# Attention scores as pairs of 64-row matmuls, early copies out of PSUM, K transposed by DMA, and biases folded into the weights

**Trace summary.** The page is one execution under the profiler, slowest core; times in us unless marked ns, Lnnn a source line. Parts: engine busy times, 40 slices in busy tenths (PEclk is TensorE's granted clock), DMA queues, the critical chain, the costliest instruction groups (busy, mean ns, idle before and its releaser), DMA issues.

```text
span 999.2 us, 25861 instructions; the slowest of 8 cores (995.1 to 999.2 us)
## 1 busy us (share of the span) xinstructions
PE 876.0 (88%) x7744; PEld 445.8 (45%) x7744; DVE 521.5 (52%) x1199; ACT 648.2 (65%) x713; POOL 503.6 (50%) x883
## 2 busy tenths in 40 slices
PE   1369888999999999999998998999999999998862
PEld 1124443445445554555553444444445555554430
DVE  4338666555555445434557777555655444433222
ACT  2024255567687888988973345767777788998940
POOL 9356676455644545344366686556544544332211
PEclk9879899999999999999999999999999999999996
DMA  9953433233323323231234443343234232120111
GB/s 188 165 93 75 96 94 90 69 80 78 80 78 84 65 55 75 65 65 44 65 65 93 119 86 102 81 95 86 69 66 80 65 60 49 33 54 12 44 32 31
DMA packets 149890, 75.64 MB, mean 76 GB/s; under 512 B 136640, under 2 KB 139872, under 8 KB 149760
## 3 DMA queue, kind: packets, MB, share of 16 engines
q1 hardware_dynamic: 144912, 67.79, 29.3%
q0 software_dynamic: 4848, 6.21, 4.3%
HBM read 29.85 MB, written 16.78 MB: 47 GB/s over the span
## 4 chain that ended last, share of the span: by engine, by line
PE 66%; DVE 8%; issue 8%; DMA 6%; POOL 6%; ACT 4%; DVEq 1%; POOLq 0%; SPq 0%; ACTq 0%
PE s_ps L613 18%; PE dn_ps L542 11%; PE dn_ps L561 11%; PE dn_ps L592 10%; PE dn_ps L631 10%; ACT e_s L832 4%; DMA xt_s<-xb 3%; PE dn_ps L539 2%; DVE x1f L766 1%; PE dn_ps L558 1%; PE dn_ps L589 1%; DMA xf<-x 1%; DMA x1t<-x1b 1%; DVE st L754 1%; DVE st L774 1%
## 5 line engine op out<-in xcount | busy, mean ns | idle before, releaser
L832 ACT ACTIVATE e_s<-s_ps,cbias 128x1024 bf16<-128x1024 f32 (+1 forms) x576 | 592.8, 1064 | 225.3 <-PE s_ps L613 212.4
L613 PE MATMUL s_ps<-qt_s,kt_s 128*128 128x512 bf16 x1088 | 325.2, 379 | 25.4 <-ACT e_s L832 20.7
L631 PEld LDWEIGHTS dn_ps<-v_s,e_s 128*128 128x128 bf16 x4328 | 188.9, 98 | 131.6 <-issue 47.4
L631 PE MATMUL dn_ps<-v_s,e_s 128*128 128x65 bf16 x4328 | 208.2, 193 | 14.6 <-POOL e_s L902 7.6
L542 PE MATMUL dn_ps<-wqkv_s,xt_s 128*128 128x512 bf16 x712 | 209.8, 385 | 0.0
L613 PEld LDWEIGHTS s_ps<-qt_s,kt_s 128*128 128x128 bf16 x1088 | 84.1, 97 | 131.4 <-issue 102.3
L561 PE MATMUL dn_ps<-wffn_s,x1t 128*128 128x512 bf16 x504 | 135.9, 395 | 0.0
L902 POOL TENSOR_SCALAR_AFFINE_SELECT e_s<-e_s 128x512 bf16<-128x512 bf16 x128 | 82.0, 641 | 90.8 <-ACT e_s L832 90.8
L592 PE MATMUL dn_ps<-wo_s,ctxt 128*128 128x512 bf16 x480 | 118.8, 383 | 0.0
L702 DVE BATCH_NORM_STATS2 st<-dn_ps 128x6 f32<-128x512 f32 x63 | 44.0, 698 | 140.3 <-PE dn_ps L561 140.1
L895 POOL TENSOR_TENSOR rot<-pa,pb 128x256 bf16<-128x256 f32 (+1 forms) x96 | 70.3, 733 | 45.0 <-DVE pb L694 43.3
(11 more groups left out here) (105 smaller groups left out, 816.0 us busy)
## 6 DMA issues: line engine op xcount, KB each, us to landing
xf<-x SPq DMA_DIRECT2D x32, 512.0 KB, 3.8
y<-x1f SPq DMA_DIRECT2D x32, 512.0 KB, 2.6
wqkv_s<-wqkv POOLq DMA_DIRECT2D x6, 512.0 KB, 26.5
wo_s<-wo POOLq DMA_DIRECT2D x2, 1024.0 KB, 38.7
xt_s<-xb SPq DMA_TRANSPOSE x32, 3.2
qt_s<-rot SPq DMA_TRANSPOSE x32, 3.1
ctxt<-ctxs SPq DMA_TRANSPOSE x32, 3.1
x1t<-x1b SPq DMA_TRANSPOSE x32, 3.1
```

Source lines behind the costliest of these rows:

```text
L613: mm = t.matmul(ps[:, o + 512 * n:o + 512 * n + 512], ktv[:, j, kv_slot(g, blk)], qt[g % QT_BUFS][:, 4 * H * 128:(4 * H + 4) * 128], start ...
L631: mm = t.matmul(ps[:, o + h * 65:o + (h + 1) * 65], esb[:, es + (4 * n + h) * 128:es + (4 * n + h + 1) * 128], vsb[:, at:at + 65], start=( ...
L832: a.activation(out=esb[:, es:es + w], in_=ps[:, o:o + w], func=AF.Exp, scale=0.125, bias=cbias[g % 2][:, 0:1]).then_inc(a_e, 1)
```

**Timings so far.**

- time, median of 3 runs: 1004.54 us (1003.66 to 1004.79)
- the profiled execution: 1000.81 us; span of its slowest core 999.2 us
- TensorE matmul busy: 876.0 us (88%), 7744 matmuls
- ScalarE busy: 648.2 us (65%)
- VectorE busy: 521.5 us (52%)
- GpSimd busy: 503.6 us (50%)
- mean granted TensorE clock of that core: 0.973
- chain that ended last: PE 66%, DVE 8%, issue 8%, DMA 6%, POOL 6%, ACT 4%

**Computes.**

```python
h = layernorm(x)
q, k, v = h @ Wq + bq, h @ Wk + bk, h @ Wv + bv        # 1024, 256, 256 columns
q, k = rotary(q), rotary(k)
scores = q @ k.T / 8, causal                          # contraction over 64 values
ctx = softmax(scores) @ v                             # each K/V head serves 4 query heads
x = x + layernorm(ctx @ Wo + bo)
f = layernorm(x)                                      # W_real, W_imag: 512x512, built from G1, G2
x = x + layernorm(concat([fr @ W_real.T - fi @ W_imag.T + b_real,
                          fr @ W_imag.T + fi @ W_real.T + b_imag]))
```

**Patch.**

- Scores: one unit is now one key block for two K/V heads. K is kept without zeros, head 2H in rows 0 to 63 and head 2H+1 in rows 64 to 127, and two 64-row matmuls at row positions 0 and 64 write two banks. There are 544 units of two matmuls where there were 576 units with 1,088 matmuls in all.
- Order: `plan` keeps a mode of TensorE, 64 rows or 128, and puts a cost of 100 ns on each switch. In 64-row mode it issues a score unit when one can go, and goes back as soon as anything of 128 rows is ready. The exponentials are kept in 32 slots of 512 columns.
- The biases of qkv and ffn: the normalized input has its last column set to 1, the last row of the weights is subtracted from all others, and the bias stands in its place. The bias of wo is added on VectorE. No bias matmul is left.
- VectorE copies the wo and ffn results out of PSUM at once; statistics and scaled adds then read the copies.
- K is transposed by a DMA instead of TensorE with two VectorE copies. The bound for the exponentials is computed on all partitions, without a matmul.
- Waits on a semaphore value that the engine has already waited for are left out.

```diff
-E_SLOTS = 10
+EA_SLOTS = 8
+EB_SLOTS = 24
...
+    return [(g, H, idx, blk) for g in range(NTILES) for H in range(2) for idx, blk in enumerate(key_blocks(g))]
...
+def e_slot(u, b):
+
+    return 512 * (u % EA_SLOTS if b == 0 else EA_SLOTS + u % EB_SLOTS)
+
+
+def e_readers(u):
+
+    return [AV_OF[u - n, b] for b, n in ((0, EA_SLOTS), (1, EB_SLOTS)) if u >= n]
...
+PE_MM, PE_FULL, PE_AV, PE_SWITCH = 228, 216, 36, 100
+AV_GROUP = 6
 SEEN = 130
-DMA_TR = 4000
+DMA_TR = 3300
...
+        "we": ("DVE", 1, 640, 720, halves, lambda g, nb: (("wo", g, nb), old("yo", g - X1_BUFS))),
+        "fe": ("DVE", 1, 600, 680, halves, lambda g, nb: (("ffn", g, nb), old("x2", g - 1))),
...
+        "ktd": ("SP", 1, 90, DMA_TR, tiles,
+                lambda g: (("rotp", g, 0), ("s", first[g - QT_BUFS + 1] - 1) if g >= QT_BUFS else None,
+                           ("s", first[NT] - 1) if g >= KV_SLOTS else None)),
...
+            room = s_next < n_units and all(a_next > n for n in e_readers(s_next))
+            can_s = (room and all(free_at[b] is not None and free_at[b] <= t for b in (2 * pair, 2 * pair + 1))
+                     and ready(t, ("qtd", UNITS[s_next][0]), ("cb", UNITS[s_next][0])))
+            n_av = av_run(t, 4 * AV_GROUP)
+            can_kt = kt_next < NTILES and free and ready(t, ("sq", kt_next))
+            job = next_job(t, free) if lo is None else None
+            can_lo = lo is not None or job is not None
+            can_d = can_lo or hi is not None or bool(waiting)
+            queued = s_next - e_next
+            act = None
+            if mode == 64:
+                second = hi is not None or bool(waiting)
+                if can_s:
+                    act = "s"
+                elif can_kt or n_av or can_lo:
+                    act = "switch"
+                elif can_lo and (second or backlog(t, free, lo, job) >= 2):
+                    act = "d"
+                elif n_av or (can_lo and not second):
+                    act = "switch"
+                elif can_d and not (lo is None and soon(t)):
+                    act = "d"
+            else:
+                if can_kt:
+                    act = "kt"
+                elif n_av and not (can_s and group >= 3 * AV_GROUP):
+                    act = "av"
+                elif can_s and (queued <= kn["lazy"] or not can_lo):
+                    act = "switch"
+                elif can_lo:
+                    act = "f"
+                elif can_d:
+                    act = "switch"
+            if act is None:
+                break
+            if act in ("d", "f") and lo is None and job is not None:
+                take(job, free[:1])
+                pos[job[0]] += 1
+                lo = {"job": job, "lo": 0, "hi": 0, "top": 7, "begun": False}
+            if act == "switch":
+                mode, group = 192 - mode, 0
+                clock["PE"] = t + PE_SWITCH
...
+                src, w, width = {"qkv": (xt[g % 2], wqkv, 1536), "wo": (ctxt[g % 2], wo, 1024),
+                                 "ffn": (x1t[g % 2], wffn, 1024)}[what]
+                mm = t.matmul(f32_of(job), src[rows, m * 128:(m + 1) * 128],
+                              w[rows, m * width + nb * 512:m * width + (nb + 1) * 512],
+                              start=start, stop=stop, tile_position=(at, 0))
+                if stop:
+                    mm.then_inc({"qkv": p_qkv, "wo": p_wo, "ffn": p_ffn}[what], 1)
+                elif handed:
+                    mm.then_inc(p_lo, 1)
...
-                        t.matmul(o, r128[:], bqkvb[:, nb * 512:(nb + 1) * 512], start=True, stop=False)
-                    else:
-                        c = m - 1
-                        mm = t.matmul(o, xt[g % 2][:, c * 128:(c + 1) * 128],
-                                      wqkv[:, c * 1536 + nb * 512:c * 1536 + (nb + 1) * 512],
-                                      start=False, stop=(c == 7))
-                        if c == 7:
-                            mm.then_inc(p_qkv, 1)
...
-                        t.transpose(bf16_of(ev, c * 128, (c + 1) * 128),
-                                    rot[g % 2][:, 1024 + c * 128:1024 + (c + 1) * 128], eyeb[:])
...
-                    H = j // 2
-                    for n, blk in enumerate(blocks):
-                        mm = t.matmul(ps[:, o + 512 * n:o + 512 * n + 512], ktv[:, j, kv_slot(g, blk)],
-                                      qt[g % QT_BUFS][:, 4 * H * 128:(4 * H + 4) * 128], start=True, stop=True)
+                    for b in range(2):
+                        rows = slice(64 * b, 64 * b + 64)
+                        mm = t.matmul(ps[:, o + 512 * b:o + 512 * b + 512], ktv[rows, H, kv_slot(g, blk)],
+                                      qt[g % QT_BUFS][rows, 4 * H * 128:(4 * H + 4) * 128],
+                                      start=True, stop=True, tile_position=(64 * b, 0))
...
+                    at = kv_slot(g, blk) * 260 + j * 65
+                    for h in range(4):
+                        mm = t.matmul(ps[:, o + h * 65:o + (h + 1) * 65],
+                                      esb[:, es + h * 128:es + (h + 1) * 128],
+                                      vsb[:, at:at + 65], start=(idx == 0 and h == 0),
+                                      stop=(last and h == 3))
...
+                    for c, n, rows in ((0, 4, 128), (4, 3, 128), (7, 1, 127)):
+                        part = bass.AP(wqkv, c * 1536 + nb * 512, [[8 * 1536, rows], [1536, n], [1, 512]])
+                        v.tensor_tensor(out=part, in0=part,
+                                        in1=bass.AP(wlast, (nb + 2) % 3 * 512, [[1536, rows], [0, n], [1, 512]]),
+                                        op=ALU.subtract).then_inc(v_sub, 1)
...
+                elif name == "we":
+                    nb = ev[2]
+                    cs = slice(512 * nb, 512 * nb + 512)
...
+                    v.tensor_tensor(out=x1f[g % X1_BUFS][:, cs], in0=f32_of(("wo", g, nb)), in1=bob[:, cs],
+                                    op=ALU.add).then_inc(v_we, 1)
...
+                    v.scalar_tensor_tensor(out=x1f[g % X1_BUFS][:], in0=x1f[g % X1_BUFS][:], scalar=rs2[g % 2][:],
+                                           in1=xf[g % X_BUFS][:], op0=ALU.mult, op1=ALU.add).then_inc(v_x1, 1)
...
+                elif name == "fe":
+                    nb = ev[2]
...
+                    v.tensor_copy(out=fo[:, 512 * nb:512 * nb + 512], in_=f32_of(("ffn", g, nb))).then_inc(v_fe, 1)
...
+                elif what == "ktd":
+                    if unmet(g_rot, 3 * g + 1):
+                        s.wait_ge(g_rot, 3 * g + 1)
+                    if g >= QT_BUFS:
+                        if unmet(p_s, UNITS_BEFORE[g - QT_BUFS + 1]):
+                            s.wait_ge(p_s, UNITS_BEFORE[g - QT_BUFS + 1])
+                    if g >= KV_SLOTS:
+                        if unmet(p_s, UNITS_BEFORE[NT]):
+                            s.wait_ge(p_s, UNITS_BEFORE[NT])
+                    s.dma_start_transpose(out=ktv[:, :, kv_slot(g, i)],
+                                          in_=rot[g % 2][:, 1024:1280]).then_inc(s_qt[g % QT_BUFS], 16)
...
+    wqkv = np.ascontiguousarray(np.concatenate([wfull[:1023], bqkv], axis=0))
+    wlast = np.ascontiguousarray(wfull[1023:])
```

More of the change, by code:

```diff
@@ L26 @@
 SINGLE_UNTIL = 5
+E_WIDTH = 512 * (EA_SLOTS + EB_SLOTS)
 def key_blocks(g):
@@ L86, in old @@
         return (name, g) + rest if g >= 0 else None
-    G = NTILES
-    side = {
[L90 to L129, removed]
-    }
@@ L149, in pool_banks, with take @@
         return [4, 5, 6, 7] + ([2, 3] if a % NT < SINGLE_UNTIL or a >= NTILES else [])
-    def take(job, choice, t):
+    def take(job, choice):
         for b in choice:
@@ L161, in give @@
             free_at[b] = t
[L163 to L172, removed]
-        a_tile = UNITS[s_next][0] if s_next < n_units else NTILES
[L174 to L177, removed]
-        else:
-            v_pos = NTILES
-        free = [b for b in pool_banks(a_tile) if free_at[b] is not None and free_at[b] <= t]
[L182 to L215, removed]
-            if (free_at[2 * pair] is not None and free_at[2 * pair + 1] is not None and free_at[2 * pair] <= t
-                    and free_at[2 * pair + 1] <= t and ready(("qtd", g), ("ktc", g), ("cb", g))
-                    and s_next - a_next < E_SLOTS):
-                out.append((s_pos + kn["s"] - kn["sboost"], "s", pair))
-        if a_next < n_units:
-            g, j, idx, blocks = UNITS[a_next]
-            ok = ready(("e", a_next), ("rot", g, 2))
-            if idx == 0:
-                ok = ok and ready(("mask", g, j)) and free
-            if ok:
-                out.append((v_pos + kn["a"] - (.05 if idx else 0.), "av", a_next))
-        return out
@@ L229, in plan @@
-    s_pair = [1]
+    pos = {"qkv": 0, "wo": 0, "ffn": 0}
+    kt_next, s_next, a_next = 0, 0, 0
+    n_units, n_avs = len(UNITS), len(AVS)
+    releases = {"rot": lambda g, nb: [("qkv", g, nb)] if nb else [],
```

(197 more changed lines are left out.)

912 lines of the change are left out of this document (480 added, 432 removed).

**Predicted.** TensorE was taken as the bound: 803 us of matmuls, less 117 for scores and 48 for biases, plus 100 for switches, gives 738; with 200 us of start, end and gaps, 938 us, range 885 to 1,000.

**Effect.** The edit cost 13.9% of the run time.

The kernel now takes 1143.72 us (median of 3 runs, 1143.26 to 1143.74) against 1004.54 us before: 1.139 times as long, 95% interval 1.1375 to 1.1408, or 139 us more. The forecast was 938 us.

A forecast was written before the change was run, and what follows sets the result against it.

The forecast's parts named there:

- the sum's cost of GpSimd: The forecast summed TensorE time only; GpSimd was not mentioned and got no term.
- is at half load and holds nothing up: VectorE: earlier copies of the wo and ffn results cost it some 80 us, without delaying the kernel.
- The pairs run side by side: Score matmuls on TensorE: the two 64-row matmuls of a pair overlap, removing 544 x 0.215 = 117 us.
- A switch costs 0.1 us: TensorE row-mode changes: 0.1 us taken from a range of 0.05 to 0.2; 1,000 switches add 100 us.
- Pairs and switches together: TensorE scores: 117 us removed by side-by-side pairs, 100 us added by 1,000 switches in about 500 visits.
- the 65 that the forecast took off its sum: TensorE work: from 803 us to 738 us, after score and bias matmuls removed and switches added.
- 200 us of start, end and gaps unchanged: TensorE's span outside its summed work: the 200 us before the change were taken to remain.
- switches of 0.2 us: TensorE mode changes that drain the array and expose the weight load: 200 us for switches, about 1,038 us in all.
- pairs that do not run side by side: Score matmuls on TensorE: without overlap the 117 us stay and the kernel takes near 1,055 us.

**Why the prediction was wrong.**

The main cause of the loss is one that the forecast did not have: three wide operations on GpSimd were rewritten as `(x - scalar) * scalar`, and each went from 1.1 to 1.2 us to 3.7 to 3.9 us. With the same three written as adds of a negated scalar, the changed kernel took 999.7 us instead of 1143.7. Put alone into the old kernel, the subtracts took it from 1004.5 to 1163.3 us. Both ways round they are worth all of the loss.

Point by point:

- The step that failed is the sum's cost of GpSimd, which was nothing. The forecast added up TensorE's matmuls, said of VectorE with its new copies that it "is at half load and holds nothing up", and did not mention GpSimd, so its three rewritten operations were priced as before without a reason. They took 365.0 us in place of 111.9, and 144 us of the kernel's time went with them.
- A share of 50% is no protection when the order is fixed ahead. GpSimd rose only to 64% of the span. When the plan was told the real durations, the kernel with its subtracts took 1033.0 us; so 111 of the 144 us were five in-order queues laid out for 1.2 us and stopping one another. One case: TensorE stood 5.95 us for squares of rotary parts, which had queued behind a 3.71 us shift (2.6 us of that are the subtract's, by estimate). With only that shift a subtract, which nothing but the output store reads, the kernel took 1042.7 us, 43 more than with three adds; TensorE's waits for the causal masks and for the squares of rotary parts grew by 27.5 us, and masks and rotary parts stand in GpSimd's queue with that shift. 33 of the 144 us stayed with an order made for the real durations; their way is open.
- The pairs run side by side: right, 0.32 us from the start of a pair to the next matmul, with a switch in it. A switch costs 0.1 us: right, from the start of four 65-column products to the pair it is 0.22 us with it and 0.12 without. The Trainium skill says in "TensorEngine Tiling (Array Packing)", under Key Properties, that changing the tiling mode drains TensorE; the 0.10 us are in line with that.
- Pairs and switches together were put at -117 and +100 us of TensorE's work, with about 1,000 switches. That held: the trace with three adds has 914, some 91 us, so by pitch the net is about -26 us. But the time shows none of it: with full 128-row matmuls and no switch it was 999.2 us against 999.7. The slowest core's mean granted clock was 0.929 with pairs and 0.954 with full matmuls, by estimate 25 us of work at the full clock; that this is where the gain went is not shown. At one pair a visit, 0.42 us with both switches stand against 0.43 us without.
- Without bias matmuls and with the rest, TensorE's busy time fell from 876 to 823 us in the kernel with three adds: 53 us, near the 65 that the forecast took off its sum. But "200 us of start, end and gaps unchanged" did not hold. This was the second step that failed, and with the adds it is most of the miss that is left: idle time of TensorE rose from 123 to 172 us (999.2 - 876.0 and 995.0 - 823.0), 49 us that used up nearly all of the saving. The first 150 us have 78.2 us of matmul time where they had 97.2, because VectorE first waits for a load of x that the change issues later and then subtracts a row from all qkv weights. With the loads put back to the start the kernel took 985.5 us, 14 less. Another 18 us are missing between 450 and 650 us, around the change of sequence (170.5 against 188.4); their cause stays open.
- The forecast named two ways to a slower kernel: switches of 0.2 us, for 1,038 us, and pairs that do not run side by side, for 1,055. The kernel was slower, but in neither way.

With the subtract apart, the change is worth -0.5% instead of the -6.6% forecast: most of the score time went for switches, and the rest of the saving for a later start, for new gaps and perhaps for a lower clock.

**What to carry to other kernels.**

Where a change rewrites an operation on GpSimd, even one on the same tile and size, price the new arithmetic from a row of that same form before anything else, and give it to whatever plans the order. An engine at half load in a kernel of fixed in-order queues can stop the others when one of its operations is late, even an operation that no product waits for, if it stands ahead of one that a product does wait for. 64-row pairs save TensorE time only where several share one visit in 64-row mode: one pair with its two switches cost 0.42 us against 0.43 for two full matmuls, two pairs about 0.64 against 0.86.

**What was unexpected of the hardware.**

- GpSimd's `tensor_scalar` with a subtract, then a multiply, over 128 x 1024 float32 (or one column less) took 3.7 to 3.9 us; with an add, then a multiply, 1.11 to 1.24 us, and with a multiply, then an add, 1.19 us. That is 3.1 to 3.3 times as long, for float32 and bfloat16 output alike and in two different kernels. To negate the scalar and add gave the fast time. Its `tensor_tensor` of 128 x 256 in the rotary step is a subtract too, before and after, and did not become slow with the change: 0.84 us before, 0.88 and 0.93 us after. The Trainium skill says in "GPSIMD Engine Reference", section 3.1, that elementwise work there is a software loop whose body sets the cost per element. The traces agree in so far as the cost went with the arithmetic alone; none of them shows the loop.
- A change between 128-row and 64-row matmuls cost 0.10 us each way: four 65-column products took 0.22 us to a 64-row pair and 0.12 to a 128-row matmul, and a pair took 0.32 us to the next 128-row matmul where one 512-column matmul takes 0.215.
- TensorE's granted clock was lower where TensorE had more idle time: 1.00 from 650 to 750 us in the kernel before, with 95.7 us of matmuls, and 0.85 in the same stretch of the kernel after, with 73.3 us. It was not idle time alone: with three adds, pairs and full matmuls left TensorE as busy as each other (823.0 and 822.8 us) and took the same time, yet the slowest core's mean clock was 0.929 with pairs and 0.954 with full matmuls. Why is open.
